# Two bias terms of a fused transformer stack made in another way: the output bias by GpSimd, the dense bias at the gates

## The chip, the cores and the metric

The kernel runs on 8 cores of one Trainium2 chip. Each core has its own four batches of the input and a copy of all weights, and the cores do not talk to each other. The metric is the device time of one execution in microseconds (us), that of the slowest core. Each core has five engines with queues of their own: TensorE (PE, matrix products), VectorE (DVE), ScalarE (ACT), GpSimd (POOL) and SyncE (SP, which only issues transfers here). An engine works through its queue in order; where an instruction needs another engine's result it waits for a semaphore, and what stands behind it in that queue waits too.

## The reference, cut to what matters

```python
x = x + tanh(g_xattn[0]) * xattn0(layernorm(x), ctx)   # 16 heads of 8, rotary, 77 context rows
x = x + tanh(g_ffn[0])   * ffn0(layernorm(x))          # 8 experts, top 2
x = x + tanh(g_xattn[1]) * xattn1(layernorm(x), ctx)   # one head
x = x + tanh(g_ffn[1])   * ffn1(layernorm(x))          # 8 experts, top 4, and a shared one

def xattn0(...): ...; return out @ Wo + bo             # bo: the output bias, 128 values
def ffn0(...):
    spikes_enc = sigmoid(x @ W_enc + b_enc)
    cont = spikes_enc @ W_s2c + b_s2c
    gate = top2(softmax(cont @ Wr + br))
    ...
    spikes_moe = sigmoid(expert_out @ W_c2s + b_c2s)
    decoded = spikes_moe @ W_dec + b_dec               # b_dec: the dense bias, 128 values
    return layernorm(decoded, ln_g, ln_b)
```

Here x is (32, 128, 128) and the context (32, 77, 128), all in float32. A core has B = 4 batches of x, each a tile of 128 rows by 128 columns.

## The kernel before, in words

All of a core's x stays in on-chip memory as one tile x[128, 4, 128]. The program is written by hand, engine by engine: each engine's block lists its instructions in the order in which they run, and semaphores join them. There is no scheduler.

The first attention runs as a loop over 16 units (UNITS): unit u is one quarter of the heads (4 of them) of batch u // 4. For a unit TensorE makes the scores (L1353), VectorE takes the maximum (L936) and subtracts it (L942), TensorE turns the result (L1364), ScalarE takes the exponential twice (L682 in float32, L685 in float16), GpSimd subtracts the second from the first (second_part, L595), which gives a second, small part of the weights, and TensorE weighs the values with both parts (L1378). TensorE lags behind by design: in the turn of u it makes scores(u), turn(u-2) and weigh(u-5). Two buffers bind GpSimd and ScalarE to each other: exps(u) overwrites what second_part(u-2) reads, and second_part(u) needs exps(u). The adds of units 13 to 15 are done by VectorE after the loop (L950), so GpSimd has 13 of them.

When a batch's four units are weighed, VectorE sums and divides (output), TensorE turns (out_turn, L1387), ScalarE copies (turned, L689), TensorE projects with Wo (out_project, L1395) and VectorE adds the product, scaled by tg = tanh(g), to x (residual0, L973). The output bias comes in at out_project: a product of one_row (a tile whose first row is ones, the rest zeros) with rows_in (a tile whose first row holds bo and b_dec, the rest zeros) puts bo into all 128 rows of the sum (L1394), ahead of the product with Wo. One float32 product stands as two matmul records in the profile.

The dense bias is prepared once: sigmoids are computed as tanh, which leaves W_dec halved and adds half its column sums to b_dec. biases() makes the column bias c_bias (L1427) and the row dec_row (L1428 and L1430) behind unit 8, in two places of one bank, and ScalarE copies both out behind unit 6's exponentials (L843, L845). dec_row is first used far later, in tail_decode_rows (L1516), once per group.

After the loop the four batches are worked in two groups (G = 2) of two batches. For group 0 the FFN starts while batches 2 and 3 still are in attention: statistics of the normalization on VectorE (front_norm, L110 and L114), the inverse root on GpSimd (pool_inverse, L125 and L128, behind its 13 adds), normalized rows on VectorE (front_rows, L133), turn (L139), copy (L144), encode (L1407), tanh (L706), input (L1418), c32 and its float32r copy (L716, L721), router logits (L1451). Between these stand what is left of attention, keep_warm (idle products, L1342) and the key and value products of the second attention (keys and values, L1442). The router's gates are a dozen small VectorE instructions; then front_input_low (L988) makes the low part of the router's input, on which GpSimd's piece_low_(2) and the hidden products of the experts wait. Then follow the experts, the second attention and the last FFN (the long stretch from 79 us on).

Of the kernel before, what the change touches and what calls it, by code (L numbers as in the profile page):

```python
# [10 lines left out]
B = BATCHES // CORES  # L11
NB = 2
# [304 lines left out]
def build(nc, x_d, ctxt_d, gates_d, wa_d, rows_d, const_d, ws_d, wf_d, wl_d, sel0_d, sel1_d, w1_d, w2_d, w3_d, out_d):  # L317
    with ExitStack() as ctx:
# [13 lines left out]
        one_row = sb("one_row", [128, T])  # L332
        wf = sb("wf", [128, NF_COLS])
# [23 lines left out]
        def ws_parts(name, i, n=128):  # L357
# [9 lines left out]
        small_in = signal("small_in", 32)  # L367
# [8 lines left out]
        sel0_zeroed, parts_zeroed, sel1_zeroed, rows_zeroed = (  # L376
            signal("sel0_zeroed"), signal("parts_zeroed", 2), signal("sel1_zeroed"), signal("rows_zeroed", 2))
# [23 lines left out]
        halves, gl_ready = signal("halves", 2), signal("gl_ready")  # L401
# [146 lines left out]
        with nc.Block() as block:  # L548

            @block.sync  # L550
            def _(sp_):
# [21 lines left out]
                sp_.dma_start(rows_in[0:1, :], rows_d).then_inc(small_in.sem, 16)  # L573
                load_piece(0)
# [15 lines left out]
            def _(pool):  # L590
# [11 lines left out]

                def ffn_bias(g):

                    pool.wait_ge(gl_ready.sem, 1)
                    pool.wait_ge(f_norm.rows.sem, f_norm.rows.upto(g))
                    nc.gpsimd.tensor_tensor(xh_of(g), xh_of(g), gl[:, 1:2, :].to_broadcast([T, NB, D]), ALU.add)\
                        .then_inc(f_bias.sem, 1)
# [21 lines left out]
                nc.gpsimd.memset(sel0[:, :].bitcast(F32), 0.0).then_inc(sel0_zeroed.sem, 1)  # L630
                nc.gpsimd.memset(router0.parts[:, :, :], 0.0).then_inc(parts_zeroed.sem, 1)
                nc.gpsimd.memset(router1.parts[:, :, :], 0.0).then_inc(parts_zeroed.sem, 1)
                pool.wait_ge(sel0_zeroed.sem, 1)
# [5 lines left out]
                for u in range(UNITS - DRAIN):  # L639
                    second_part(u)  # L640
                f_norm.pool_inverse(nc, pool, 0, exponent)
# [35 lines left out]
            def _(act):  # L677
# [21 lines left out]
                def front_tanh(g):  # L699
                    act.wait_ge(enc_made.sem, g + 1)  # L700
                    if g == 0:
                        act.wait_ge(halves.sem, 2)
                    if g:
                        act.wait_ge(c_made.sem, g)
                    for i in range(2):
                        nc.scalar.activation(te[:, i, :], bank_f[g][:, i * GT:(i + 1) * GT], ACT.Tanh,  # L706
                                             bias=half_b[:, i:i + 1], scale=0.5).then_inc(enc_tanh.sem, 1)

                def front_input(g):
                    act.wait_ge(c_made.sem, g + 1)  # L710
                    if g == 0:
                        act.wait_ge(bias_ready.sem, 2)
                    if g:
                        act.wait_ge(l_made.sem, g)
                        act.wait_ge(c_ready.sem, g)
                    nc.scalar.activation(c32[:, :], bank_f[g][:, 0:GT], ACT.Identity, bias=c_bias[:, :])\  # L716
                        .then_inc(c_full.sem, 1)
# [103 lines left out]
                for u in range(UNITS):  # L821
                    exps(u)
                    if u == 2:
                        act.wait_ge(small_in.sem, 32)
                        nc.scalar.activation(tg[:, :], g_raw[:, :], ACT.Tanh).then_inc(gate_tanh.sem, 1)
                        act.wait_ge(wf_in.sem, 16)
                        nc.scalar.mul(half_w[:, :], wf[:, WF["s2c"][0]:WF["dec"][1]], 0.5).then_inc(halves.sem, 1)
                        nc.scalar.mul(half_b[:, :], wf[:, WF["b_enc"][0]:WF["b_c2s"][1]], 0.5).then_inc(halves.sem, 1)
# [11 lines left out]
                    if u == 6:  # L840
# [4 lines left out]
                        nc.scalar.copy(dec_row[:, :], bank_m[:, 2:2 + D]).then_inc(bias_ready.sem, 1)  # L845
# [10 lines left out]
                turned(B - 1)  # L856
                nc.scalar.mul(gl.rearrange("p a d -> p (a d)"), wf[:, WF["ln_g"][0]:WF["ln_b"][1]], tg[:, 2:3])\
# [64 lines left out]
            def _(dve):  # L922
# [48 lines left out]
                def residual0(b):  # L971
                    dve.wait_ge(w_done.sem, b + 1)
                    nc.vector.scalar_tensor_tensor(out=x[:, b, :], in0=bank_w[:, T:T + D], scalar=tg[:, 0:1],  # L973
# [228 lines left out]
                for u in range(UNITS):  # L1202
# [21 lines left out]
                    if u == 2 * QUADS + 1:  # L1224
                        dve.wait_ge(parts_zeroed.sem, 2)
# [112 lines left out]
            def _(pe):  # L1338
# [51 lines left out]
                def out_project(b):  # L1390
                    pe.wait_ge(ot_ready.sem, b + 1)
                    if b == 0:
                        pe.wait_ge(small_in.sem, 32)
                    nc.tensor.matmul(bank_w[:, T:T + D], one_row[:, :], rows_in[:, 0:D], start=True, stop=False)  # L1394
                    nc.tensor.matmul(bank_w[:, T:T + D], ot[:, b % 2, :], wa[:, WA["o"][0]:WA["o"][1]], start=False,  # L1395
# [26 lines left out]
                def biases():  # L1422

                    row = bank_m[:, 2:2 + D]
                    pe.wait_ge(halves.sem, 2)
                    for i in range(2):
                        nc.tensor.matmul(bank_m[:, 0:1], half_weights("s2c", i), ones[:, 0:1], start=i == 0, stop=i == 1)  # L1427
# [57 lines left out]
                def expert_bias(g):  # L1485
                    if g == 0:
                        pe.wait_ge(piece_low.sem, small)
# [21 lines left out]
                def tail_decode_rows(g):  # L1509

                    if g == 0:
                        pe.wait_ge(router0.ready.sem, 1)
                    else:
# [169 lines left out]
                for u in range(UNITS):  # L1683
# [13 lines left out]
                    if u == 2 * QUADS:  # L1697
                        biases()
# [17 lines left out]
                values()  # L1716
                out_turn(B - 1)
# [191 lines left out]
```

## Time and profile before

| | |
|---|---|
| median of 3 runs | 142.36 us (142.29 to 142.41) |
| the profiled execution | 142.32 us |
| its span (slowest core, core 1) | 140.5 us |
| spans of the cores | 139.9 to 140.5 us |
| granted TensorE clock, by core | 0.998 to 1.000 |
| TensorE products (PE) | 131.0 us busy, 93% of the span |
| VectorE (DVE) | 104.6 us, 74% |
| ScalarE (ACT) | 71.6 us, 51% |
| GpSimd (POOL) | 51.8 us, 37% |

The shares are means over stages with different limits. The change touches the stretch from 17 to 46 us, in which the first attention ends and the first FFN begins. In the 40 slices of the profile (3.5 us each) GpSimd is at 6 to 8 tenths in slices 5 to 10, TensorE and ScalarE at 7 to 9, VectorE at 8 or 9: there all four are near their limit. Idle time of an engine that is not the bound costs nothing. In the views of the trace, a row gives start and length in us, the engine, the line, what is written and read, and in brackets how long the engine sat idle before it and what ended that. Ends of neighbours overlap by some 0.1 us, so how long an instruction holds its engine is best read from the next one's start. Names stand without buffer numbers; "a_" ahead of a name is the first attention's own memory, so a_p is p32, p1 or p2, and a_ss the shifted scores.

### The profile page before, as it was taken

Reading aid. Unit: us, or ns where it says so; the run is one execution under the profiler, and the core shown is the slowest. Engines: PE = TensorE matmul, PEld = TensorE weight load, DVE = VectorE, ACT = ScalarE, POOL = GpSimd, SP = SyncE. Lnnn points to the kernel's source line nnn. Section 1 sums busy time; section 2 is a strip of 40 time slices with the busy share of each in tenths; the row PEclk is TensorE's granted clock in tenths of the full one; section 3 lists DMA queues with packets and bytes.
Section 4 is the critical chain, followed back from the end, with each engine's and each line's share of the span. In section 5 each row is a group of like instructions: output and inputs, shape, how many; then the busy total and the mean of one; then the engine's idle time right before and its main releaser. Section 6 shows DMA issues by size and latency. Waiting matters only on the chain.

```text
span 140.5 us, 3066 instructions; the slowest of 8 cores (139.9 to 140.5 us)
## 1 busy us (share of the span) xinstructions
PE 131.0 (93%) x1013; PEld 112.5 (80%) x1013; DVE 104.6 (74%) x345; ACT 71.6 (51%) x169; POOL 51.8 (37%) x63
## 2 busy tenths in 40 slices
PE   6986999998998999898999999979999999999992
PEld 2464778887784888545798999979999999999992
DVE  0489999989889761685878798699869757766673
ACT  3053799887765795625855753432333433332330
POOL 8506688688170979622750257200200000000000
PEclk9999999999999999999999999999999999999999
DMA  3768996000024299000000000000000010000001
GB/s 122 169 175 193 269 314 249 0 0 7 0 45 178 69 290 245 26 0 2 5 0 0 0 0 5 0 5 0 5 0 0 5 37 0 0 7 0 0 0 37
DMA packets 4929, 8.64 MB, mean 61 GB/s; under 512 B 655, under 2 KB 2704, under 8 KB 4896
## 3 DMA queue, kind: packets, MB, share of 16 engines
q1 hardware_dynamic: 4690, 8.10, 20.2%
q0 software_dynamic: 80, 0.29, 0.7%
q8 instruction: 8, 0.13, 0.4%
q10 hardware_dynamic: 144, 0.07, 0.2%
q14 instruction: 7, 0.06, 0.1%
HBM read 8.19 MB, written 0.26 MB: 60 GB/s over the span
## 4 chain that ended last, share of the span: by engine, by line
PE 74%; DVE 12%; issue 5%; ACT 4%; POOL 2%; DVEq 0%; POOLq 0%; ACTq 0%
PE bank L1643 14%; PE bank L305 8%; PE bank L306 8%; PE bank L307 8%; PE bank L1342 5%; PE bank L1353 5%; PE bank L1498 5%; PE bank L1364 3%; DVE a_ss L942 2%; DVE a_mx L936 2%; PE bank L1482 2%; PE bank L139 1%; PE bank L1622 1%; PE bank L1523 1%; PE bank L1470 1%
## 5 line engine op out<-in xcount | busy, mean ns | idle before, releaser
L794 ACT ACTIVATE si<-bank 128x256 f32<-128x256 f32 x48 | 18.5, 385 | 32.3 <-PE bank L307 32.3
L1643 PE MATMUL bank<-l_w,gated 128*128 128x128 f32 x192 | 28.6, 274 | 0.0
L1115 DVE TENSOR_TENSOR gated<-bank,si 128x256 f32<-128x256 f32 x48 | 20.1, 419 | 6.9 <-ACT si L794 6.1
L1643 PEld LDWEIGHTS bank<-l_w,gated 128*128 128x128 f32 x192 | 25.1, 190 | 0.0
L305 PE MATMUL bank<-xh,w1l 128*128 128x256 f32 x48 | 17.9, 373 | 0.0
L595 POOL TENSOR_TENSOR a_p<-a_p 77x512 f16<-77x512 f32 x13 | 14.9, 1153 | 3.7 <-ACT a_p L685 3.3
L1342 PE MATMUL bank<-idle 128*128 128x512 bf16 x37 | 12.8, 461 | 1.2 <-DVE idle L1179 1.2
L306 PE MATMUL bank<-xl,w1h 128*128 128x256 f32 x48 | 13.6, 282 | 0.0
L307 PE MATMUL bank<-xh,w1h 128*128 128x256 f32 x48 | 13.5, 281 | 0.0
L307 PE MATMUL bank<-xh,w2h 128*128 128x256 f32 x48 | 13.4, 278 | 0.0
L306 PE MATMUL bank<-xl,w2h 128*128 128x256 f32 x48 | 13.4, 278 | 0.0
L305 PE MATMUL bank<-xh,w2l 128*128 128x256 f32 x48 | 13.4, 278 | 0.0
L1353 PE MATMUL bank<-a_kb,a_qz 128*128 128x308 f32 x32 | 11.7, 452 | 1.3 <-DVE a_qz L1163 1.1
L682 ACT ACTIVATE a_p<-bank 77x512 f32<-77x512 f32 x16 | 9.5, 594 | 2.9 <-PE bank L1364 2.6
L600 POOL TENSOR_TENSOR w1l<-ring,w1h 128x768 fp32r<-128x768 f32 x4 | 7.3, 1832 | 9.5 <-DVE router_parts L289 7.0
L1125 DVE TENSOR_TENSOR gated<-bank,gated 128x256 f32<-128x256 f32 x16 | 6.7, 420 | 5.0 <-PE bank L1622 5.0
L1142 DVE SCALAR_TENSOR_TENSOR x<-bank,l_gx,x 128x128 f32<-128x128 f32 x32 | 9.6, 341 | 1.1 <-PE bank L1643 0.5
L1364 PEld LDWEIGHTS bank<-const,a_ss 128*77 128x77 f32 x64 | 7.9, 147 | 2.7 <-DVE a_ss L942 0.5
L1364 PE MATMUL bank<-const,a_ss 128*77 128x128 f32 x64 | 9.7, 273 | 0.4 <-ACT a_p L685 0.4
L685 ACT ACTIVATE a_p<-bank 77x512 f16<-77x512 f32 x16 | 9.4, 588 | 0.0
L306 PEld LDWEIGHTS bank<-xl,w1h 128*128 128x128 f32 x48 | 9.2, 192 | 0.1
L1498 PE MATMUL bank<-gated,we 128*128 128x256 f32 x32 | 9.3, 384 | 0.0
(215 smaller groups left out, 314.1 us busy)
## 6 DMA issues: line engine op xcount, KB each, us to landing
ring<-in_w SPq DMA_DIRECT2D x8, 384.0 KB, 9.6
l_w<-in_w SPq DMA_DIRECT2D x4, 384.0 KB, 7.9
wf<-in_wf SPq DMA_DIRECT2D x1, 526.5 KB, 4.4
ring<-in_ws SPq DMA_DIRECT2D x2, 256.0 KB, 6.3
we<-in_ws SPq DMA_DIRECT2D x1, 512.0 KB, 7.8
a_wa<-in_wa SPq DMA_DIRECT2D x3, 128.0 KB, 4.1
wl<-in_wl SPq DMA_DIRECT2D x1, 265.0 KB, 4.6
x<-in_x SPq DMA_DIRECT2D x1, 256.0 KB, 3.0
```

The lines of the kernel that those rows point to most:

```text
L305: nc.tensor.matmul(out, w_low, m_high, start=start, stop=False)
L306: nc.tensor.matmul(out, w_high, m_low, start=False, stop=False)
L307: return nc.tensor.matmul(out, w_high, m_high, start=False, stop=stop)
L595: nc.gpsimd.tensor_tensor(p2[:, u % 4, :], p32[:, u % 2, :], p1[:, u % 4, :], ALU.subtract)\
L794: nc.scalar.activation(si[:, n % 2, :], bank_h1[n % 2][:, 0:GT], ACT.Silu).then_inc(si_ready.sem, 1)
L1115: nc.vector.tensor_tensor(out, bank_h2[n % 2][:, 0:GT], si[:, n % 2, :], ALU.mult)\
L1142: nc.vector.scalar_tensor_tensor(out=x[:, b, :], in0=sum_at(k, t), scalar=tg[:, 3:4] if e is None else gx[:, g, t, e:e + 1], in1=x[:, b, : ...
L1342: nc.tensor.matmul(bank[:, :], idle[:, 0:128], idle[:, :], start=True, stop=True)
L1353: nc.tensor.matmul(bank_s[u % 2][:, 0:NQ * S].rearrange("t (j s) -> t j s", j=NQ), qz[:, c, b * T:(b + 1) * T], kb[:, :, b, :], start=True ...
L1364: last = nc.tensor.transpose(bank_t[u % 2][0:S, j * T:(j + 1) * T], ss[:, u % 3, j, :], ident)
L1498: nc.tensor.matmul(bank_y[:, 0:GT], we2[:, e * 2 * M0:(e + 1) * 2 * M0], hp[:, n % 3, :], start=False, stop=e == E0 - 1).then_inc(y_made.s ...
L1643: made = nc.tensor.matmul(sum_at(k, t), ag[:, n % 4, t * T:(t + 1) * T], w3[:, c * 128:(c + 1) * 128], start=first and (final or t == 0), ...
```

## The change

- A new tile bo[128, 128] is filled by a transfer that reads the bias row 128 times, once per partition. It is issued on SyncE's queue behind rows_in and ahead of the pieces of the weights.
- ScalarE scales it by tanh(g) in place, behind the other scalings after unit 2. The exponentials of unit 3 stand behind it.
- GpSimd adds it to both batches of a group of x in one instruction (output_bias), behind its adds of units 5 and 9. residual0 waits for that (x_biased).
- The product with one_row in out_project goes away (4 in all).
- biases() is split: input_bias stays behind unit 8 and makes the column alone; output_row makes the dense bias's row between values and the last out_turn, in another bank. Its copy on ScalarE moves from behind unit 6 to behind turned(3).
- expert_bias(0) and tail_decode_rows(0) wait for that copy.
- Some semaphores are joined: halves becomes scalings (3), sel0_zeroed and parts_zeroed become tables_zeroed (3), small_in counts three transfers.

```diff
@@ -330,6 +330,7 @@
         one_row = sb("one_row", [128, T])
+        bo = sb("bo", [128, D])
         wf = sb("wf", [128, NF_COLS])
@@ -373,8 +374,8 @@
         exponent_set = signal("exponent_set")
-        sel0_zeroed, parts_zeroed, sel1_zeroed, rows_zeroed = (
-            signal("sel0_zeroed"), signal("parts_zeroed", 2), signal("sel1_zeroed"), signal("rows_zeroed", 2))
+        tables_zeroed, sel1_zeroed, rows_zeroed = signal("tables_zeroed", 3), signal("sel1_zeroed"), signal("rows_zeroed", 2)
+        x_biased = signal("x_biased", G)
         idle_ready = signal("idle_ready")
@@ -571,6 +572,7 @@
                 sp_.dma_start(rows_in[0:1, :], rows_d).then_inc(small_in.sem, 16)
+                sp_.dma_start(bo[:, :], rows_d[0:1, 0:D].to_broadcast([128, D])).then_inc(small_in.sem, 16)
                 load_piece(0)
@@ -600,6 +602,13 @@
+                def output_bias(g):
+
+                    pool.wait_ge(scalings.sem, 3)
+                    nc.gpsimd.tensor_tensor(xh_of(g), xh_of(g),
+                                            bo.rearrange("p (o d) -> p o d", o=1).to_broadcast([T, NB, D]), ALU.add)\
+                        .then_inc(x_biased.sem, 1)
+
                 def ffn_bias(g):
@@ -638,6 +647,8 @@
                     second_part(u)
+                    if u in (5, 9):
+                        output_bias((5, 9).index(u))
                 f_norm.pool_inverse(nc, pool, 0, exponent)
@@ -821,11 +832,13 @@
                     if u == 2:
-                        act.wait_ge(small_in.sem, 32)
+                        act.wait_ge(small_in.sem, 48)
                         nc.scalar.activation(tg[:, :], g_raw[:, :], ACT.Tanh).then_inc(gate_tanh.sem, 1)
                         act.wait_ge(wf_in.sem, 16)
-                        nc.scalar.mul(half_w[:, :], wf[:, WF["s2c"][0]:WF["dec"][1]], 0.5).then_inc(halves.sem, 1)
-                        nc.scalar.mul(half_b[:, :], wf[:, WF["b_enc"][0]:WF["b_c2s"][1]], 0.5).then_inc(halves.sem, 1)
+                        nc.scalar.mul(half_w[:, :], wf[:, WF["s2c"][0]:WF["dec"][1]], 0.5).then_inc(scalings.sem, 1)
+                        nc.scalar.mul(half_b[:, :], wf[:, WF["b_enc"][0]:WF["b_c2s"][1]], 0.5).then_inc(scalings.sem, 1)
+                        act.wait_ge(gate_tanh.sem, 1)
+                        nc.scalar.mul(bo[:, :], bo[:, :], tg[:, 0:1]).then_inc(scalings.sem, 1)
                     if u == QUADS:
@@ -842,7 +855,6 @@
                             .then_inc(bias_ready.sem, 1)
-                        nc.scalar.copy(dec_row[:, :], bank_m[:, 2:2 + D]).then_inc(bias_ready.sem, 1)
                 front_tanh(0)
@@ -854,6 +866,8 @@
                 turned(B - 1)
+                act.wait_ge(bias_made.sem, 2)
+                nc.scalar.copy(dec_row[:, :], bank_y[:, 0:D]).then_inc(bias_ready.sem, 1)
                 nc.scalar.mul(gl.rearrange("p a d -> p (a d)"), wf[:, WF["ln_g"][0]:WF["ln_b"][1]], tg[:, 2:3])\
@@ -970,6 +984,7 @@
                     dve.wait_ge(w_done.sem, b + 1)
+                    dve.wait_ge(x_biased.sem, b // NB + 1)
                     nc.vector.scalar_tensor_tensor(out=x[:, b, :], in0=bank_w[:, T:T + D], scalar=tg[:, 0:1],
@@ -1389,10 +1404,7 @@
                     pe.wait_ge(ot_ready.sem, b + 1)
-                    if b == 0:
-                        pe.wait_ge(small_in.sem, 32)
-                    nc.tensor.matmul(bank_w[:, T:T + D], one_row[:, :], rows_in[:, 0:D], start=True, stop=False)
-                    nc.tensor.matmul(bank_w[:, T:T + D], ot[:, b % 2, :], wa[:, WA["o"][0]:WA["o"][1]], start=False,
+                    nc.tensor.matmul(bank_w[:, T:T + D], ot[:, b % 2, :], wa[:, WA["o"][0]:WA["o"][1]], start=True,
                                      stop=True).then_inc(w_done.sem, 1)
@@ -1419,12 +1431,20 @@
-                def biases():
-
-                    row = bank_m[:, 2:2 + D]
-                    pe.wait_ge(halves.sem, 2)
+                def input_bias():
+
+                    pe.wait_ge(scalings.sem, 2)
                     for i in range(2):
-                        nc.tensor.matmul(bank_m[:, 0:1], half_weights("s2c", i), ones[:, 0:1], start=i == 0, stop=i == 1)
+                        last = nc.tensor.matmul(bank_m[:, 0:1], half_weights("s2c", i), ones[:, 0:1], start=i == 0,
+                                                stop=i == 1)
+                    last.then_inc(bias_made.sem, 1)
+
+                def output_row():
+
+                    row = bank_y[:, 0:D]
+                    pe.wait_ge(o_sum.sem, B - 1)
+                    pe.wait_ge(on_ready.sem, B - 1)
+                    pe.wait_ge(small_in.sem, 48)
                     nc.tensor.matmul(row, ones[:, :], rows_in[:, D:2 * D], start=True, stop=False)
@@ -1484,6 +1504,7 @@
                     if g == 0:
+                        pe.wait_ge(bias_ready.sem, 2)
                         pe.wait_ge(piece_low.sem, small)
@@ -1510,6 +1531,7 @@
                         pe.wait_ge(router0.ready.sem, 1)
+                        pe.wait_ge(bias_ready.sem, 2)
                     else:
@@ -1695,7 +1717,7 @@
                     if u == 2 * QUADS:
-                        biases()
+                        input_bias()
                 turn(UNITS - 2)
@@ -1714,6 +1736,7 @@
                 values()
+                output_row()
                 out_turn(B - 1)
```

GpSimd's queue over the attention loop, where a_p is the second-part add and f_norm_work the inverse of group 0's normalization. Before:

```order
22 L595 TENSOR_TENSOR a_p<-a_p 77x512 x13
23 L125 TENSOR_SCALAR f_norm_work<-f_norm_mv 128x2
24 L128 TENSOR_TENSOR f_norm_work<-f_norm_work,exponent 128x2
25 L643 MEMSET l_sel 128x3072
26 L600 TENSOR_TENSOR wsl<-ring,wsh 128x384
```

and now:

```order
22 L597 TENSOR_TENSOR a_p<-a_p 77x512 x6
23 L608 TENSOR_TENSOR x<-x,bo 128x256
24 L597 TENSOR_TENSOR a_p<-a_p 77x512 x4
25 L608 TENSOR_TENSOR x<-x,bo 128x256
26 L597 TENSOR_TENSOR a_p<-a_p 77x512 x3
27 L125 TENSOR_SCALAR f_norm_work<-f_norm_mv 128x2
28 L128 TENSOR_TENSOR f_norm_work<-f_norm_work,exponent 128x2
29 L654 MEMSET l_sel 128x3072
30 L602 TENSOR_TENSOR wsl<-ring,wsh 128x384
```

Two adds of 128x256 now stand between the thirteen, ahead of the inverse.

TensorE's queue from batch 2's projection to the gates' turn (router_parts), where wl,ctxt are the values and idle the warming products. Before:

```order
71 L1394 MATMUL bank<-rows_in,one_row 128x128
72 L1395 MATMUL bank<-a_wa,a_ot 128x128
73 L1342 MATMUL bank<-idle 128x512
74 L1451 MATMUL bank<-wf,c 128x8 x2
75 L1442 MATMUL bank<-wl,ctxt 77x128 x4
76 L1387 MATMUL bank<-const,a_on 128x128
77 L1342 MATMUL bank<-idle 128x512 x2
78 L1394 MATMUL bank<-rows_in,one_row 128x128
79 L1395 MATMUL bank<-a_wa,a_ot 128x128
80 L1342 MATMUL bank<-idle 128x512 x2
81 L295 MATMUL bank<-const,router_parts 128x128 x2
```

and now:

```order
69 L1471 MATMUL bank<-wf,c 128x8 x2
70 L1462 MATMUL bank<-wl,ctxt 77x128 x4
71 L1448 MATMUL bank<-rows_in,ones 128x128
72 L1450 MATMUL bank<-half_w,ones 128x128 x2
73 L1402 MATMUL bank<-const,a_on 128x128
74 L1357 MATMUL bank<-idle 128x512 x2
75 L1407 MATMUL bank<-a_wa,a_ot 128x128
76 L1357 MATMUL bank<-idle 128x512 x2
77 L295 MATMUL bank<-const,router_parts 128x128 x2
```

The one_row products are gone, and the dense bias's three products stand ahead of the last turn of attention.

ScalarE's queue from the last turned copy to the gates' copy (gt). Before:

```order
59 L689 COPY a_ot<-bank 128x128
60 L857 ACTIVATE gl<-wf,tg 128x256
61 L693 CAST w1h<-ring 128x768
62 L300 CAST gt<-bank 128x256
63 L731 ACTIVATE si<-bank,wf 128x256 x4
```

and now:

```order
59 L700 COPY a_ot<-bank 128x128
60 L870 COPY dec_row<-bank 128x128
61 L871 ACTIVATE gl<-wf,tg 128x256
62 L704 CAST w1h<-ring 128x768
63 L300 CAST gt<-bank 128x256
64 L742 ACTIVATE si<-bank,wf 128x256 x4
```

The copy of dec_row stands between.

## Rows read from the trace of the kernel before

**Rows 1.** The chain that ended last, 17 to 47 us: start, length, engine, tile, line.
```profile
23.40 0.33 PE bank L1428 x2
23.73 0.45 PE bank L1430 x4
...
30.23 0.45 PE bank L1364 x4
```

**Rows 2.** What VectorE waited for, 17 to 46 us: us in total, times, longest.
```profile
DVE f_xn L133 <- POOL f_norm_work L128: 0.6, 1, 0.6
DVE x L973 <- PE bank L1395: 0.5, 2, 0.3
DVE a_mx L936 <- PE bank L1353: 0.3, 1, 0.3
```

**Rows 3.** What GpSimd waited for, 17 to 36 us.
```profile
POOL a_p L595 <- ACT a_p L685: 3.3, 7, 0.9
```

**Rows 4.** VectorE in order of time: start, length, line, idle before and its releaser.
```profile
29.03 0.48 DVE L936 TENSOR_REDUCE a_mx<-bank 128x4 f32<-128x308 f32 x1 [0.26 <-PE bank L1353]
...
33.94 0.30 DVE L114 BATCH_NORM_AGGREGATE f_norm_mv<-f_norm_stats 128x2 f32<-128x6 f32 x2
...
35.68 0.60 DVE L133 TENSOR_SCALAR f_xn<-x,f_norm_mv,f_norm_work 128x128 f32<-128x128 f32 x2 [0.56 <-POOL f_norm_work L128]
...
41.05 0.35 DVE L973 SCALAR_TENSOR_TENSOR x<-bank,tg,x 128x128 f32<-128x128 f32 x1 [0.34 <-PE bank L1395]
...
45.13 0.42 DVE L988 TENSOR_TENSOR cs<-c,cs 64x256 fp32r<-64x256 f32 x1
```

**Rows 5.** GpSimd in order of time.
```profile
17.73 2.27 POOL L595 TENSOR_TENSOR a_p<-a_p 77x512 f16<-77x512 f32 x2 [0.57 <-ACT a_p L685]
20.43 3.56 POOL L595 TENSOR_TENSOR a_p<-a_p 77x512 f16<-77x512 f32 x3 [0.43 <-ACT a_p L685]
...
33.41 1.15 POOL L595 TENSOR_TENSOR a_p<-a_p 77x512 f16<-77x512 f32 x1 [0.39 <-ACT a_p L685]
34.65 0.19 POOL L125 TENSOR_SCALAR f_norm_work<-f_norm_mv 128x2 f32<-128x2 f32 x1
...
50.89 1.43 POOL L607 TENSOR_TENSOR x<-x,gl 128x256 f32<-128x256 f32 x2 [0.80 <-DVE f_xn L133]
```

**Rows 6.** TensorE in order of time.
```profile
40.41 0.39 PE L1394 MATMUL bank<-rows_in,one_row 128*128 128x128 f32 x2
40.63 0.39 PE L1395 MATMUL bank<-a_wa,a_ot 128*128 128x128 f32 x2
...
41.14 0.61 PE L1451 MATMUL bank<-wf,c 128*128 128x8 f32 x4
...
43.19 0.33 PE L1387 MATMUL bank<-const,a_on 128*128 128x128 f32 x1 [0.51 <-DVE a_on L967]
```

**Rows 7.** ScalarE in order of time.
```profile
19.28 0.58 ACT L682 ACTIVATE a_p<-bank 77x512 f32<-77x512 f32 x1
...
21.29 0.41 ACT L833 ACTIVATE bvt<-wl,tg 128x128 f32<-128x128 f32 x1
21.68 0.59 ACT L682 ACTIVATE a_p<-bank 77x512 f32<-77x512 f32 x1
...
22.65 0.61 ACT L693 CAST wsh<-ring 128x512 fp32r<-128x512 f32 x1
23.15 0.60 ACT L682 ACTIVATE a_p<-bank 77x512 f32<-77x512 f32 x1
...
24.37 0.26 ACT L845 COPY dec_row<-bank 128x128 f32<-128x128 f32 x1
...
45.63 0.38 ACT L300 CAST gt<-bank 128x256 fp32r<-128x256 f32 x1 [0.68 <-PE bank L295]
```

**Rows 8.** Transfers: issuer, count, size, median us from issue to landing.
```profile
ring<-in_ws SPq DMA_DIRECT2D x2, 256.0 KB, 6.3
```

**Rows 9.** Costliest groups: busy, mean ns of one, idle before.
```profile
L1115 DVE TENSOR_TENSOR gated<-bank,si 128x256 f32<-128x256 f32 x48 | 20.1, 419 | 6.9 <-ACT si L794 6.1
```

More of the change, by code:

```diff
@@ L366, in build @@
         wk_in, wq_in = signal("wk_in", 16), signal("wq_in", 16)
-        small_in = signal("small_in", 32)
+        small_in = signal("small_in", 48)
         wf_in, wl_in, sel0_in, sel1_in = (signal(f"{n}_in", 16) for n in ("wf", "wl", "sel0", "sel1"))
@@ L400, in build @@
         router0 = Router(signal, sb, "router0", K0, cc("tri"), ident, 0, False)
-        halves, gl_ready = signal("halves", 2), signal("gl_ready")
+        scalings, gl_ready = signal("scalings", 3), signal("gl_ready")
         bias_made, bias_ready = signal("bias_made"), signal("bias_ready", 2)
@@ L629, in _ @@
                 pool.wait_ge(a0_norm.rows.sem, B)
[L630 to L633, printed above, removed]
+                nc.gpsimd.memset(sel0[:, :].bitcast(F32), 0.0).then_inc(tables_zeroed.sem, 1)
+                nc.gpsimd.memset(router0.parts[:, :, :], 0.0).then_inc(tables_zeroed.sem, 1)
+                nc.gpsimd.memset(router1.parts[:, :, :], 0.0).then_inc(tables_zeroed.sem, 1)
+                pool.wait_ge(tables_zeroed.sem, 1)
                 nc.gpsimd.dma_start(sel0[0:2 * E0, :], sel0_d.bitcast(F32R)).then_inc(sel0_in.sem, 16)
@@ L701, in front_tanh @@
                     if g == 0:
-                        act.wait_ge(halves.sem, 2)
+                        act.wait_ge(scalings.sem, 2)
                     if g:
@@ L711, in front_input @@
                     if g == 0:
-                        act.wait_ge(bias_ready.sem, 2)
+                        act.wait_ge(bias_ready.sem, 1)
                     if g:
@@ L1224, in _ @@
                     if u == 2 * QUADS + 1:
-                        dve.wait_ge(parts_zeroed.sem, 2)
+                        dve.wait_ge(tables_zeroed.sem, 3)
                         nc.vector.memset(router1.parts[:, :, E1:E1 + 1], 1.0).then_inc(small_ready.sem, 1)
```

## The prediction

> **What bounds the kernel now.** I read the chain of waits first: from about 19 to 30.7 us it lies on TensorE alone, the dense bias product in it [rows 1], so dropping products there looks like a plain gain. I then read who waits for whom between 17 and 46 us, the stretch that the change touches. VectorE waits there four times in all: 0.3 us in front of one maximum, 0.5 us over two residual adds, and 0.6 us for GpSimd in front of the first normalized rows of the FFN [rows 2]. So VectorE is nearly as full as TensorE. The maximum of unit 12, at 29.03, is the first that waits for its scores, 0.26 [rows 4]. After that the views lead to one place, the pivot: the normalized rows of group 0 (L133, at 35.68) wait 0.56 for GpSimd [rows 4]. Their statistics were ready at 34.24 (33.94 plus 0.30), but GpSimd started the inverse at 34.65, right behind its last second-part add, which ended at 34.56 [rows 5]. The whole front of group 0 (turn, encode, tanh, input, router) hangs on it, and VectorE's own queue stands behind those rows. So attention ends when GpSimd gets through its queue, and the change puts work into that queue.
>
> A second place lies between 40.4 and 45.6. After front_input TensorE does the bias product and the projection of batch 2 [rows 6]; the residual add (41.05) waits 0.34 for them [rows 4], and from there VectorE waits for nothing up to the low part of the router's input at 45.13 (its four waits all lie earlier). The experts hang on that one.
>
> **The parts and their cost.** *Taken from TensorE in the loop:* the dense bias product at unit 8, 0.33 and 0.45 [rows 1], together 0.78, and two one_row products of at least 0.22 (40.41 to 40.63) [rows 6]: 1.2 in all. What gains? VectorE had no wait before 29.03 and gets nothing earlier there; only the 0.26 goes at once. Behind it TensorE, ScalarE and VectorE can run 0.5 or more earlier, if GpSimd lets them; group 0's statistics would be there at about 33.7 (estimate: 34.24 less the 0.26, and 0.3 since batch 1's projection comes earlier, its one_row product gone).
>
> *Added to ScalarE:* scaling the bias, 128x128 by tg. Its form is bvt's (L833): from 21.29 to the next start at 21.68, so 0.39 [rows 7]. ScalarE is busy without a gap there, so unit 3's exponentials move from 19.28 to 19.67. The copy of dec_row (0.26 [rows 7]) goes from unit 6 to the gates.
>
> *Added to GpSimd:* two adds of 128x256. The same form, x plus a row, took 1.43 for two in a row, so 0.72 each and 0.71 apart [rows 5]. That is 1.42 in a queue which has ten second-part adds (units 3 to 12) between 20.43 and 34.56. Such an add takes 1.15, and two in a row took 2.27, so one starts 1.12 behind the other [rows 5]. 10 x 1.12 = 11.2 of 14.13: 2.9 were idle, and all idle of that queue is a wait for ScalarE [rows 3].
>
> Now the walk. Unit u's exponentials need GpSimd's add of unit u-2, and the add of u needs those exponentials. They take ScalarE 0.97 a unit (21.68 to 22.65) [rows 7], their end comes 0.1 later, and a hand-over is 0.08.
> - Add 3 starts at 20.82 (was 20.43), add 4 at 21.94. Exponentials 5 start at 22.10 (19.67, two units of 0.97, and the 0.49 of bqs and bvt), so add 5 runs from 23.25 to 24.40.
> - First bias add 24.37, add 6 from 25.08 to 26.23, add 7 from 26.20.
> - Exponentials 8 wait for add 6: 26.31. Add 8 starts at 27.46. Behind exponentials 8 stands a cast of 0.50 (22.65 to 23.15 for its like [rows 7]), so exponentials 9 start at 27.78 and add 9 runs from 28.93 to 30.08.
> - Second bias add 30.05, add 10 from 30.76 to 31.91, add 11 from 31.88. Exponentials 12 wait for add 10: 31.99. Add 12 starts at 33.14 (was 33.41 [rows 5]) and ends at 34.29.
> By that the inverse starts at 34.38 instead of 34.65: **-0.27**. The idle left in this walk is 0.8. With none left GpSimd would end at 20.82 + 11.2 + 1.42 + 0.03 = 33.47; then the statistics decide, at 33.75, a gain of 0.9. With half of the old idle kept (1.45) the inverse would start at 35.03, a loss of 0.38. I take the walk, since each step in it rests on a duration of its own.
>
> At the residual add of batch 2 a product of 0.22 goes [rows 6], out of a wait of 0.34 [rows 4]. VectorE carries all of it to 45.13: the router's logits, ready at 41.75 (41.14 plus 0.61 [rows 6]), come in its queue 0.35 + 0.61 + 0.26 of work behind the residual add's start, so not before 41.9. **-0.22**. The wait for x_biased, added to each residual add, finds GpSimd's bias adds (done at 25.1 and 30.8) long past: nothing, at most 0.05 each.
>
> *The dense product ahead of the last turn:* 0.78 of TensorE, where the last turn at 43.19 waited 0.51 for VectorE [rows 6]. That turn moves to about 43.05 on a clock that the two terms have moved by 0.49, so 0.3 late; but behind it one_row's product is gone (0.22 to 0.33), and two pairs of warming products stand ahead of the gates' turn, which waits for VectorE. Nothing; 0.3 if that cover were gone. On ScalarE the copy stands ahead of gl, a cast and the gates' copy, which was idle 0.68 before 45.63 [rows 7]. Copy 0.16 to 0.26 and the late turn 0.3 leave about 0.2 of it. Nothing.
>
> *The bias transfer,* 64 KB, is issued ahead of the first pieces, whose like landed 6.3 us after issue at 9.1 [rows 8]; so near 15.5, and it is asked for behind unit 2's exponentials, ahead of 19.28; the pieces are read from 22.65 on [rows 7]. Nothing.
>
> Sum: -0.27 - 0.22 = -0.49. The profiled execution took 142.32 with a span of 140.5 (1.8 around it), 0.04 under the median of 142.36. 142.36 - 0.49 = 141.87, so **141.9 us**.
>
> A rule speaks against the place of the adds. On a tile of 128x256 with two inputs VectorE took 0.42 [rows 9] and GpSimd 0.72 [rows 5], 1.7 times as much. The Trainium skill, GPSIMD Engine Reference, 4.1 Engine selection, sends elementwise adds to VectorE, since GpSimd is some two times slower on two inputs; the trace nearly agrees. By that rule they would be 2 x 0.42 in VectorE's queue, whose only wait up to 29.03 is 0.26: the first alone would eat it and the second delay the statistics. By the rows GpSimd has 2.9 idle for its 1.42. What is left of the rule, that the adds hurt where they are, is the first rival.
>
> **Rivals.**
> *GpSimd becomes the bound and attention ends later (slower).* For: its slack falls from 2.9 to under 1, and each of its adds holds exponentials two units later, so a delay comes back. Place: the end of add 12. The pivot breaks even at 1.07 of idle left, or at 0.85 for a bias add. It costs over 0.28 in the whole, past the second term's 0.22, from 1.57 of idle, or from a bias add of 1.1 on. At 1.15, as the other adds, it is -0.27 + 2 x 0.44 - 0.22 = +0.39; with half the old idle as well +1.0; I put it at 142.8. Against: two adds of the form in a row took 1.43, and the form is known.
> *The loop gains in full.* GpSimd keeps up and the statistics decide: -0.9 - 0.22 = -1.12, 141.2. For: TensorE's 1.2. Against: it needs GpSimd with no idle at all.
> *Both gains are eaten.* A wait for GpSimd takes the place of the wait for TensorE, the inverse starts at 34.65 as before, and the copy on ScalarE or the dense product takes the 0.22: 142.36, or 142.2 with half of the second term. For: three engines lie within 0.3 us of each other.
> *The clock falls.* TensorE runs out of work for about 0.6 us ahead of group 0's turn. It stood idle 0.51 at 43.19, and the granted clock of this core is 0.999 over the span, so this gets a small chance; it would cost some tenths.
>
> **Chances.** Forecast (141.6 to 142.05) 0.50, full gain 0.08, both eaten 0.25, GpSimd the bound 0.15, the clock 0.02. About 0.2% (0.28 us) is what a measurement of this kernel can tell from no change: under 142.08 is faster, over 142.64 slower. Faster 0.58 (the forecast and the full gain), same 0.27, slower 0.15. The range reaches from 141.4 to 142.6: the end of the full gain and most of GpSimd's case lie outside.
>
> **What would show it.** In the profile after: bias adds at 0.71 to 0.74; GpSimd's idle between adds 3 and 12 under 1.1 us; the inverse near 34.4, directly behind add 12, with statistics ready by 33.8; the residual add of batch 2 waiting about 0.1 instead of 0.34; the low part of the router's input at 44.6; the gates' copy on ScalarE still with some idle ahead of it. I am wrong if add 12 starts after 33.41, or if the gates' copy starts right behind a cast.

## The result and the profile after

The changed kernel took 141.99 us in the median of 10 runs (141.77 to 142.20), the kernel before 142.38 beside it (142.23 to 142.50). The ratio is 0.9974, interval 0.9965 to 0.9982: 0.37 us faster (the medians are 0.39 apart), a little over the 0.28 us that can be told from no change. Forecast were 141.9 and a gain of 0.49. Run again later, beside a kernel before of 142.60 instead of 142.38, the changed kernel's ratio was 0.9974 again (0.9961 to 0.9987). In a few executions some cores ran at a lower granted clock and took longer; the times, ratios and traces here are those of the others.

The span of the slowest core went from 140.5 to 140.2 us. The stretch of interest, GpSimd of the changed kernel in order of time (start, length, line; L597 is the second-part add, L608 the bias add):

```profile
20.73 3.56 POOL L597 TENSOR_TENSOR a_p<-a_p 77x512 f16<-77x512 f32 x3 [0.72 <-ACT a_p L696]
24.25 0.72 POOL L608 TENSOR_TENSOR x<-x,bo 128x256 f32<-128x256 f32 x1
24.93 2.27 POOL L597 TENSOR_TENSOR a_p<-a_p 77x512 f16<-77x512 f32 x2
27.56 1.16 POOL L597 TENSOR_TENSOR a_p<-a_p 77x512 f16<-77x512 f32 x1 [0.36 <-ACT a_p L696]
29.05 1.15 POOL L597 TENSOR_TENSOR a_p<-a_p 77x512 f16<-77x512 f32 x1 [0.33 <-ACT a_p L696]
30.16 0.73 POOL L608 TENSOR_TENSOR x<-x,bo 128x256 f32<-128x256 f32 x1
30.85 3.56 POOL L597 TENSOR_TENSOR a_p<-a_p 77x512 f16<-77x512 f32 x3
34.49 0.19 POOL L125 TENSOR_SCALAR f_norm_work<-f_norm_mv 128x2 f32<-128x2 f32 x1
```

Against [rows 5]: add 3 starts 0.30 later (ScalarE scales the bias first), the two bias adds stand between, and still the inverse starts 0.16 earlier, at 34.49 instead of 34.65. Only two gaps of 0.36 and 0.33 are marked behind add 3.

What VectorE waited for between 17 and 46 us, and four of its instructions in order of time:

```profile
DVE f_xn L133 <- POOL f_norm_work L128: 1.0, 1, 1.0
DVE a_mx L950 <- PE bank L1368: 0.2, 1, 0.2
```

```profile
33.37 0.30 DVE L114 BATCH_NORM_AGGREGATE f_norm_mv<-f_norm_stats 128x2 f32<-128x6 f32 x2
...
35.53 0.60 DVE L133 TENSOR_SCALAR f_xn<-x,f_norm_mv,f_norm_work 128x128 f32<-128x128 f32 x2 [0.98 <-POOL f_norm_work L128]
...
40.68 0.35 DVE L988 SCALAR_TENSOR_TENSOR x<-bank,tg,x 128x128 f32<-128x128 f32 x1
...
44.76 0.42 DVE L1003 TENSOR_TENSOR cs<-c,cs 64x256 fp32r<-64x256 f32 x1
```

The statistics come 0.57 earlier than in [rows 4] (33.67 for 34.24), but the wait for GpSimd behind them grew from 0.56 to 0.98: most of what TensorE gave back turned into that wait. The residual add of batch 2 no longer waits visibly and starts 0.37 earlier, and so does the low part of the router's input (44.76 for 45.13). That is the whole gain: from here on the two traces run in parallel to the end.

Profiles of different runs have this stretch up to 0.7 us apart (the event below starts at 18.34 in e1 and at 19.08 in g2), so all traces are compared from one event ahead of everything that the edits give the engines to do: the start of the tanh of the gates on ScalarE. The changed kernels let it wait for one transfer more, but in every trace it starts 0.47 or 0.48 behind the start of the exponentials ahead of it, so nothing holds it. In the kernel before and in the changed one:

```profile
18.57 0.20 ACT L825 ACTIVATE tg<-g_raw 128x4 f32<-128x4 f32 x1
```

```profile
18.59 0.20 ACT L836 ACTIVATE tg<-g_raw 128x4 f32<-128x4 f32 x1
```

Us behind that start, each a start in a trace's row less that start (statistics: their end; last add: the end of VectorE's last instruction):

| kernel | statistics | inverse | rows | residual 2 | low part | last add | ratio to before |
|---|---|---|---|---|---|---|---|
| before | 15.67 | 16.08 | 17.11 | 22.48 | 26.56 | 119.91 | 1 |
| changed | 15.08 | 15.90 | 16.94 | 22.09 | 26.17 | 119.53 | 0.9974 |
| e1 no bias adds | 15.08 | 15.71 | 16.75 | 21.89 | 25.97 | 119.37 | 0.9952 |
| e2 adds at unit 2, behind the inverse | 15.09 | 15.72 | 16.75 | 22.31 | 26.39 | 119.77 | 0.9984 |
| e3 second add behind the inverse | 15.08 | 15.72 | 16.75 | 22.31 | 26.39 | 119.75 | 0.9988 |
| e4 dense product back at unit 8 | 15.22 | 16.05 | 17.08 | 22.23 | 26.31 | 119.65 | 0.9981 |
| f1 adds in gaps (units 2, 7) | 15.08 | 15.72 | 16.75 | 21.90 | 25.98 | 119.35 | 0.9961 |
| f2 second add behind VectorE's rows | 15.08 | 15.71 | 16.75 | 22.02 | 26.10 | 119.47 | 0.9960 |
| f3 adds on VectorE | 15.87 | 16.39 | 17.42 | 22.57 | 26.65 | 120.14 | 1.0017 |
| f4 before, no product in batch 2 | 15.67 | 16.07 | 17.10 | 22.25 | 26.33 | 119.67 | 0.9984 |
| g1 as f1, cast later | 15.02 | 15.64 | 16.67 | 21.82 | 25.90 | 119.26 | 0.9955 |
| g2 as f1, once more | 15.09 | 15.71 | 16.74 | 21.90 | 25.97 | 119.38 | 0.9969 |
| g3 changed, once more | 15.09 | 15.89 | 16.92 | 22.07 | 26.15 | 119.57 | 0.9974 |
| g4 before, dense move alone | 15.54 | 15.94 | 16.98 | 22.35 | 26.43 | 119.84 | 0.9995 |

The rows are those of each trace's slowest core; in every trace the inverse of the other seven cores lies within 0.02 of it. The intervals of the ratios are about 0.001 to either side; each is given with its experiment. In this table the change's gain is 0.17 up to the rows and 0.22 between rows and residual.

### The profile page after: what moved, and what is told of

Read it like the earlier page. It is cut to its first block, busy times and chain, and to the rows that moved or that the text cites. A ratio compares the mean times of both kernels' runs of the same rounds, so it can differ in the third digit from the quotient of the medians.

```text
span 140.2 us, 3058 instructions; the slowest of 8 cores (139.8 to 140.2 us)
## 1 busy us (share of the span) xinstructions
PE 130.4 (93%) x1005; PEld 111.3 (79%) x1005; DVE 104.3 (74%) x345; ACT 71.9 (51%) x170; POOL 53.0 (38%) x65
## 4 chain that ended last, share of the span: by engine, by line
PE 71%; DVE 10%; POOL 10%; issue 4%; ACT 3%; DVEq 0%; POOLq 0%; ACTq 0%
PE bank L1665 14%; POOL a_p L597 9%; PE bank L305 8%; PE bank L306 8%; PE bank L307 8%; PE bank L1357 6%; PE bank L1519 5%; PE bank L1502 2%; PE bank L1368 2%; PE bank L139 2%; PE bank L1490 2%; PE bank L1430 1%; PE bank L1644 1%; PE bank L1545 1%; PE bank L1419 1%
## 5 line engine op out<-in xcount | busy, mean ns | idle before, releaser
L597 POOL TENSOR_TENSOR a_p<-a_p 77x512 f16<-77x512 f32 x13 | 14.9, 1155 | 2.3 <-ACT a_p L696 2.0
```

Of the source, the lines that this page charges most:

```text
L597: nc.gpsimd.tensor_tensor(p2[:, u % 4, :], p32[:, u % 2, :], p1[:, u % 4, :], ALU.subtract)\
```

## The experiments

**No bias adds (e1).** Left out of the changed kernel:

```diff
-                    if u in (5, 9):
-                        output_bias((5, 9).index(u))
...
-                    dve.wait_ge(x_biased.sem, b // NB + 1)
```

> The changed kernel without GpSimd's two bias adds and the wait for them (the output bias is scaled and then left out of the result). Theory A: the adds hold back add 10 and so the exponentials of unit 12 by only about 0.2 us, since in the profile after ScalarE's cast and copy end at 31.9 and the exponentials start at 32.10. So the inverse of group 0 starts near 34.28 instead of 34.49 and the time is 141.99 - 0.2 = 141.8. Theory B: the adds are all that stands between the inverse and the statistics (ready at 33.67): inverse at 33.75, time 141.25. Theory C: the adds cost nothing: 142.0.

Measured: 141.74 us, ratio 0.9952 (0.9939 to 0.9965) with 142.35 before; the output bias is missing from the result. The inverse comes 0.19 earlier than in the changed kernel, not 0.8, and the last add 0.16 earlier: theory A. ScalarE and GpSimd of this kernel show what holds the inverse without the adds:

```profile
31.49 0.27 ACT L698 COPY a_ot<-bank 128x128 f32<-128x128 f32 x1
31.64 0.61 ACT L691 ACTIVATE a_p<-bank 77x512 f32<-77x512 f32 x1
```

```profile
32.81 1.15 POOL L597 TENSOR_TENSOR a_p<-a_p 77x512 f16<-77x512 f32 x1 [0.38 <-ACT a_p L694]
34.05 0.19 POOL L125 TENSOR_SCALAR f_norm_work<-f_norm_mv 128x2 f32<-128x2 f32 x1
```

The exponentials of unit 12 follow the copy at once, and add 12 follows them. In the changed kernel the copy stands at 31.74 and the exponentials at 32.10, 0.21 later than the copy would let them: they wait for add 10, which the second bias add pushed back (30.85 plus 1.15: it ends at 32.00). So the adds cost 0.2 of their 1.4 us, and the next bound behind GpSimd is ScalarE, not the statistics.

**The adds moved (e2, e3).** The second add behind the inverse, where GpSimd was idle 3.89 us; in e2 the first behind unit 2 as well:

```diff
-                    if u in (5, 9):
-                        output_bias((5, 9).index(u))
+                    if u == 2:
+                        output_bias(0)
                 f_norm.pool_inverse(nc, pool, 0, exponent)
+                output_bias(1)
```

> The changed kernel with the first bias add behind GpSimd's add of unit 2, where it idled 0.72 us ahead of 20.73, and the second behind the inverse of group 0, where it idled 3.89 us. Theory A: as without the adds, 141.8, the inverse near 34.28. Theory B: 141.25. Theory C: 142.0. If GpSimd and VectorE hinder each other where both read on-chip memory (second add beside VectorE's second parts at 36 us), those instructions lengthen beyond 0.70 and 0.73 and the time is up to 0.4 more than without the adds.

> The changed kernel with the second bias add alone moved behind the inverse; the first stays behind unit 5. Theory A: the first add costs nothing, as in the profile after the exponentials of unit 8 were released by TensorE's turn at 26.41 and not by GpSimd's add 6; so 141.8, the same as with both moved. Theory B (both adds count, 0.71 each in one queue): half way between the changed kernel and the kernel with both moved.

Measured: e2 142.17, ratio 0.9984 (0.9975 to 0.9993); e3 142.24, ratio 0.9988 (0.9979 to 0.9997). Both are slower than without the adds by 0.4 to 0.5: the 141.8 of theory A did not come. Against the changed kernel the ratios are higher by 0.0010 and 0.0014 with intervals that overlap; the last add is 0.24 and 0.22 later in the traces. The inverse did come where A put it (15.72), and e3's equals e2's, so the first bias add behind unit 5 costs nothing. The loss lies behind the inverse. GpSimd and VectorE of e3:

```profile
35.26 0.71 POOL L608 TENSOR_TENSOR x<-x,bo 128x256 f32<-128x256 f32 x1
```

```profile
35.31 1.01 DVE L133 TENSOR_SCALAR f_xn<-x,f_norm_mv,f_norm_work 128x128 f32<-128x128 f32 x2 [0.79 <-POOL f_norm_work L128]
```

The two normalized rows take 1.01 instead of 0.60. Taken singly, the first of them lasts 754 ns, against 343 to 348 in the changed kernel, and the second 335. The first ends at 36.06, 0.09 behind the end of GpSimd's add (35.97); the second, with GpSimd idle, is as always. On all eight cores of e3 the longer one lasts 751 to 754 ns. The expectation of e2 had allowed for such a loss, but at VectorE's second parts, not at the rows. The 0.41 stand in the table between rows and residual (5.56 instead of 5.15). The Trainium skill, SBUF — State Buffer, in its section on the two separate sides, says that the port pair of VectorE and GpSimd is held by one of them for a whole instruction, and that it concerns VectorE where it runs in a two-port mode or reads two tiles from on-chip memory. That the first row, begun 0.05 behind GpSimd's add, ends just behind it agrees with that, if the row runs in such a mode, which the trace does not tell. Its growth of 0.41 is less than its overlap with the add (0.66), so not all of its work stood still meanwhile. That the place beside the add lengthens the row is shown by f2 below; that it is the port which does it is not.

**The adds in gaps (f1, f2).** f1 asks for `u in (2, 7)`: GpSimd idles 0.72 behind unit 2 and, in e2's trace, 0.68 behind unit 7. f2 keeps e2's places but holds the second add until VectorE's second part of unit 14 is done:

```diff
+                pool.wait_ge(p2_ready.sem, UNITS - 1)
                 output_bias(1)
```

> The changed kernel with the bias adds behind GpSimd's adds of units 2 and 7, where the profile of the kernel with both adds moved shows it idle 0.72 and 0.68 us. Theory A2 (the adds cost nothing in an idle gap of GpSimd and beside VectorE instructions that read PSUM; what spoiled the moved second add is that the two normalized rows of VectorE, which read and write on-chip memory alone, stretched from 0.60 to 1.01 us beside it): inverse at 34.3, normalized rows 0.60 us again, time as without the adds, 141.75 (before 142.35). Theory D (reading or adding the bias early costs elsewhere, and the place beside the rows is not the cause): 142.15, as with the adds moved behind unit 2 and the inverse.

> The changed kernel with the first bias add behind unit 2 and the second behind the inverse, but held until VectorE's second part of unit 14 is done (near 37.3), so that it stands beside a sum that reads PSUM (0.60 us) and beside the start of a second part that reads two on-chip tiles. Theory A2: the normalized rows take 0.60 again; the second part of unit 15 is held back or stretched by 0.1 to 0.2 us, of which 0.12 is covered by VectorE's slack ahead of batch 2's residual: 141.75 to 141.85. Theory D: 142.15.

Measured, with 142.61 before on this chip: f1 142.03, ratio 0.9961 (0.9948 to 0.9975), f2 142.02, ratio 0.9960 (0.9947 to 0.9973). The microseconds of the expectations were set on a chip with 142.35 before; in ratios they are 0.9958 and 0.9958 to 0.9965, and both hold, while the 0.9986 of theory D lies outside both intervals. In both the rows are back at 0.60. GpSimd and VectorE of f2:

```profile
37.28 0.73 POOL L608 TENSOR_TENSOR x<-x,bo 128x256 f32<-128x256 f32 x1 [2.04 <-DVE a_p L966]
```

```profile
35.28 0.60 DVE L133 TENSOR_SCALAR f_xn<-x,f_norm_mv,f_norm_work 128x128 f32<-128x128 f32 x2 [0.80 <-POOL f_norm_work L128]
...
37.12 0.60 DVE L973 TENSOR_REDUCE bank<-bank 128x144 f32<-128x432 f32 x1
37.74 0.81 DVE L966 TENSOR_TENSOR a_p<-a_p 77x512 f16<-77x512 f32 x1
```

The sum beside the add (it reads PSUM) keeps its 0.60; the second part, two tiles from on-chip memory, takes 0.81 instead of 0.69 for 0.27 of overlap. The residual is 0.12 later than in f1: the slack that the expectation had counted on ahead of it covered nothing. The last add is 0.12 later too, which the two times are too coarse to show. So, read from the traces, the same add costs 0.41 beside the rows, 0.12 beside that second part and nothing in GpSimd's own gaps (f1's columns are e1's within 0.02).

**The adds on VectorE (f3).**

```diff
+                    if u in (5, 9):
+                        own = slice((5, 9).index(u) * NB, (5, 9).index(u) * NB + NB)
+                        dve.wait_ge(scalings.sem, 3)
+                        nc.vector.tensor_tensor(x[:, own, :], x[:, own, :],
+                                                bo.rearrange("p (o d) -> p o d", o=1).to_broadcast([T, NB, D]), ALU.add)\
+                            .then_inc(x_biased.sem, 1)
```

> The changed kernel with the two bias adds on VectorE, behind its instructions of units 5 and 9, instead of on GpSimd. VectorE has no wait up to 28.68 us, so each add moves it back by its length. Theory A: 2 x 0.42 by the like of a 128x256 add, less the 0.16 of wait at 28.68 and less what the exponentials of unit 12 have to spare: the inverse some 0.5 to 0.7 later than without adds (34.28), time 142.3 to 142.5. Rival (VectorE hides them as GpSimd does): 141.8 to 142.0.

Measured: 142.84, ratio 1.0017 (1.0008 to 1.0026), slower than before by 0.24. Its queue has no gap: the statistics come 0.79 later than in e1 and the inverse 0.68, within the 0.5 to 0.7 expected. But the adds were not 2 x 0.42. VectorE's two adds and the GpSimd second-part add that runs beside the second of them:

```profile
20.66 0.42 DVE L1240 TENSOR_TENSOR x<-x,bo 128x256 f32<-128x256 f32 x1
...
27.02 0.75 DVE L1240 TENSOR_TENSOR x<-x,bo 128x256 f32<-128x256 f32 x1
```

```profile
26.33 1.15 POOL L597 TENSOR_TENSOR a_p<-a_p 77x512 f16<-77x512 f32 x1 [0.35 <-ACT a_p L694]
```

The first took 0.42; the second, begun while GpSimd's add ran, took 0.75 (739 to 749 ns on the eight cores), no less than GpSimd needs for such an add. So 0.33 of the delay is again two engines in each other's way, and f3 does not tell what the adds would cost on VectorE without that. The time came out 0.1 above its range; 0.14 of the loss arises behind the low part (120.14 less 26.65, against 119.91 less 26.56), at the two normalized rows of the second attention, which take 0.74 instead of 0.60 though each lasts 346 ns as before. What parts them is open.

**The parts of the TensorE work (e4, f4, g4).** e4 is the changed kernel with the dense product and its copy where they were, g4 the kernel before with these two moved and nothing else, f4 the kernel before without the bias product of batch 2, where the product with Wo then starts the sum and the result lacks the output bias:

```diff
-                    nc.tensor.matmul(bank_w[:, T:T + D], one_row[:, :], rows_in[:, 0:D], start=True, stop=False)
+                    if b != 2:
+                        nc.tensor.matmul(bank_w[:, T:T + D], one_row[:, :], rows_in[:, 0:D], start=True, stop=False)
```

> The changed kernel with the dense bias product back behind unit 8 and its copy back behind unit 6; the output bias by GpSimd stays. Theory A: 0.78 us more on TensorE at 23.3 delay the turn of unit 8 and the exponentials of unit 8 from 26.41 to 26.52, and the rest of the chain by the same: +0.1, 142.1. Theory B: TensorE is the bound in the loop and all 0.78 count: 142.8. Theory C: nothing, 142.0, or a little faster since the gates are rid of the product and the copy.

> The kernel before, without the product that puts the output bias into batch 2's sum (batch 2's output bias is left out). Theory A: its residual add starts 0.22 earlier and VectorE carries that to the router: 142.36 - 0.22 = 142.15. Rival (the 0.22 are eaten behind it by the router's logits or by ScalarE): 142.36.

> The kernel before with only the dense bias product and its copy moved to the gates; the output bias still by four one_row products. Theory A: the exponentials of units 8 to 12 hang on TensorE, on which the first one_row product (0.31) still stands ahead of the turn of unit 9; so the inverse comes 0 to 0.2 earlier than before, the residual add of batch 2 keeps its 0.22, and the time is 142.2 to 142.38, ratio 0.9988 to 1.0. Rival (the 0.78 taken from TensorE's loop count): ratio 0.9945.

Measured: e4 142.10, ratio 0.9981 (0.9972 to 0.9990); f4 142.37 with 142.61 before, ratio 0.9984 (0.9971 to 0.9998); g4 142.47 with 142.60 before, ratio 0.9995 (0.9986 to 1.0004). f4's residual of batch 2 is 0.23 earlier, its inverse is not (16.07 for 16.08), and the end is 0.24 earlier: the second term of the forecast, alone. The dense move is worth 0.15 at the inverse in the changed kernel (16.05 for 15.90) and 0.14 in the kernel before, of 0.78 taken away, and 0.12 and 0.07 at the end. What is left in e4 is the output bias alone: 0.03 at the inverse (16.05 for 16.08; also the 0.37 of e1 less this 0.15 and less the 0.19 of the adds), 0.25 at the residual and 0.26 at the end, two thirds of the whole gain. g4's time alone does not stand out from no change, as its interval holds 1. What stops it in g4, TensorE and GpSimd:

```profile
25.62 0.33 PE L1388 MATMUL bank<-const,a_on 128*128 128x128 f32 x1 [0.29 <-ACT a_p L685]
...
26.43 0.47 PE L1395 MATMUL bank<-rows_in,one_row 128*128 128x128 f32 x2
```

```profile
33.30 1.15 POOL L595 TENSOR_TENSOR a_p<-a_p 77x512 f16<-77x512 f32 x1 [0.39 <-ACT a_p L685]
34.54 0.19 POOL L125 TENSOR_SCALAR f_norm_work<-f_norm_mv 128x2 f32<-128x2 f32 x1
```

The 0.78 are gone at unit 8, but the turn of batch 0's heads (L1388) still waits for VectorE's divided output, which no TensorE work had delayed (the row names ScalarE, but in the code this instruction waits for the division alone, and in the changed kernel the same wait names it). It starts only 0.19 earlier than before (7.02 behind the tanh for 7.21); the rest of the 0.78 ends in that wait and ahead of it.

**The cast moved (g1), and the repeats (g2, g3).** g1 is f1 with ScalarE's third cast behind unit 12 instead of 11 (`u in (5, 8, 12)`); g2 is f1 once more, g3 the changed kernel once more, all on one chip.

> The version with the bias adds in GpSimd's gaps, and ScalarE's cast of the third weight piece moved from behind unit 11 to behind unit 12, where ScalarE idles 0.56 us. Theory A: once the adds are out of the way, what holds the exponentials of unit 12, add 12 and the inverse is ScalarE's own queue (cast 0.40, copy 0.15), so the inverse comes 0.3 to 0.4 earlier (15.35 us after the tanh of the gates instead of 15.72) and the time is 0.3 to 0.4 under the version with the adds in the gaps: ratio to before about 0.9935. Rival (the inverse waits for the statistics or for TensorE's turn): 0 to 0.1 under it.

> The version with the bias adds behind units 2 and 7 once more, on one chip with the changed kernel. Theory A: 0.15 to 0.2 us under the changed kernel, ratio to before 0.996.

> The changed kernel once more, on the same chip: ratio to before 0.9974.

Measured, with 142.60 before: g1 141.95, ratio 0.9955 (0.9943 to 0.9967); g2 142.14, 0.9969 (0.9958 to 0.9980); g3 142.23, 0.9974 (0.9961 to 0.9987). g1's theory A fell: the inverse gained 0.08, not 0.35. With the cast gone ScalarE waits for the next engine, TensorE's turn, ahead of the exponentials of unit 12:

```profile
31.98 0.59 ACT L693 ACTIVATE a_p<-bank 77x512 f32<-77x512 f32 x1 [0.24 <-PE bank L1379]
```

g1 is 0.65 us under the kernel before. Against the changed kernel it is 0.3 under on the same chip, with intervals of the ratios that overlap, and 0.27 at the end in the traces. For f1's version against the changed kernel the expectation was 0.15 to 0.2; the times on the chip that ran both (g2, g3) differ by 0.1, with intervals that overlap, so they do not show it. The traces do: each kernel was traced twice (changed and g3, f1 and g2), and the last add lies 119.50 to 119.60 behind the tanh on all cores of the changed kernel and 119.30 to 119.39 with the adds in the gaps.

## Why the prediction was right, and where it was off

*The second term was right to size and place.* 0.22 for one_row ahead of batch 2's residual: 0.22 in the table (5.37 between rows and residual before, 5.15 after), and 0.23 with that product alone gone (f4). The wait for x_biased cost nothing visible, and VectorE carried all of it to the router's input, as said.

*The first term had the right mechanism and was too large:* 0.27 forecast, 0.16 measured (0.17 to 0.18 on the common clock). The step that failed is "Exponentials 8 wait for add 6: 26.31". ScalarE of the changed kernel, and TensorE:

```profile
26.41 0.59 ACT L693 ACTIVATE a_p<-bank 77x512 f32<-77x512 f32 x1 [0.17 <-PE bank L1379]
...
31.74 0.27 ACT L700 COPY a_ot<-bank 128x128 f32<-128x128 f32 x1
32.10 0.59 ACT L693 ACTIVATE a_p<-bank 77x512 f32<-77x512 f32 x1
```

```profile
25.61 0.33 PE L1402 MATMUL bank<-const,a_on 128*128 128x128 f32 x1 [0.29 <-DVE a_on L981]
25.77 0.60 PE L1379 MATMUL bank<-const,a_ss 128*77 128x128 f32 x4
```

They waited for TensorE's turn of unit 8, which stands behind the turn of batch 0's output, which waits for VectorE's division (25.26 to 25.55). In f1, where no bias add stands ahead of add 6, they start 7.81 behind the tanh (26.65 less 18.84), in the changed kernel 7.82: add 6 did not hold them. I had walked GpSimd and ScalarE and left TensorE's queue out of that step. From there the kernel runs behind the walk by a constant 0.1: exponentials 8 at 26.41 for 26.31, add 8 at 27.56 for 27.46, add 9 at 29.05 for 28.93, exponentials 12 at 32.10 for 31.99, the inverse at 34.49 for 34.38. That it is no more is partly luck. Up to there the walk was too late, by 0.09 from the scaling of the bias on and by 0.15 at add 6, which ended at 26.08 (24.93 plus 1.15) and not at 26.23. With a hand-over of 0.08 GpSimd alone would have let the exponentials start at 26.16; TensorE held them 0.25 longer, and the two misses left 0.1.

*Other steps.* Bias adds 0.72 and 0.73, spaced 0.68 and 0.69 (said 0.71). Scaling the bias moved the exponentials of unit 3 by 0.31 from 19.28 to 19.59, not 0.39: it took the length 0.39, but 0.29 to the next start. Statistics at 33.67 (said 33.7), but not by the parts that were named: the maximum of unit 12 came 0.37 earlier on the common clock (10.09 behind the tanh for 10.46), not 0.26, and it still waited 0.16; its queue had gained ahead of it, where the prediction had said that VectorE gets nothing earlier; the residual add of batch 1 added 0.21, not 0.3. Statistics were never the next bound, though: with the adds gone (e1) the inverse was at 15.71 and the statistics at 15.08, so the rival "the loop gains in full" could not have come true even with a free GpSimd; its 0.9 was mis-sized, as ScalarE's cast and copy stand between. The dense product ahead of the last turn cost nothing, and ScalarE kept 0.35 of idle ahead of the gates' copy, where I had said about 0.2:

```profile
43.51 0.27 ACT L870 COPY dec_row<-bank 128x128 f32<-128x128 f32 x1
43.66 0.52 ACT L871 ACTIVATE gl<-wf,tg 128x256 f32<-128x256 f32 x1
44.08 0.83 ACT L704 CAST w1h<-ring 128x768 fp32r<-128x768 f32 x1
45.26 0.37 ACT L300 CAST gt<-bank 128x256 fp32r<-128x256 f32 x1 [0.35 <-PE bank L295]
```

The residual add of batch 2 starts 0.12 behind the end of VectorE's work ahead of it (39.08 plus 1.48, 40.68), as said. The low part of the router's input came at 44.76, not 44.6, by the 0.1 of the first term. The transfer was hidden: ScalarE had no wait ahead of the tanh. The granted clock stayed at 0.998 to 1.0 although TensorE waited 0.34 ahead of group 0's turn; the rival of the clock did not come. Following the rule that the prediction names, to send such adds to VectorE, would have cost here: f3 made the kernel 0.24 slower than before, in part for the reason that the prediction gave (no gap in that queue), in part since the second add took 0.75 beside GpSimd.

## What to carry to other kernels

Where four engines pass a unit on in a ring, work taken from one is worth only what the next limit leaves: 1.2 us off TensorE gave 0.37 at the pivot with no adds on GpSimd (e1, 15.71 for 16.08) and 0.18 with them, and 0.22 more where one product stood right in front of a wait. Walk every queue that feeds a step, not just the two that look full; the walk's largest miss, 0.25, was the queue left out. For added work look for gaps of its engine, and look at what the neighbour runs there: a GpSimd add cost 0 in that engine's gaps, 0.2 in its full queue (the second one; the first cost nothing behind unit 5), and 0.4 in a gap of 3.9 us that began just as VectorE's critical instruction did.

## What was not expected of the hardware

A VectorE instruction that reads a single on-chip float32 tile (128x128, two per-row scalars) lasted 754 instead of 345 ns while GpSimd added two on-chip tiles, and ended 0.09 us behind GpSimd's end; a VectorE sum out of PSUM beside the same add kept its 0.60 us. I had thought only of instructions with two tiles in. Of those, one with 0.27 us of overlap grew by 0.12 (0.69 to 0.81, f2), and one with 0.46 of overlap (27.02 to 27.48) by 0.33 (0.42 to 0.75, f3); the row grew by 0.41 for 0.66. In all three GpSimd's add had begun first and the growth is less than the overlap. VectorE's first add of f3 began 0.28 ahead of a GpSimd add (20.66, 20.94) and kept its 0.42.
